# The row of maxima in the long attention body: copied into the operand by VectorE in place of ScalarE

## The edit

In the long body `copy_maxima` moves from ScalarE, where it stood one and two items behind the row (`row_beside`), to VectorE, at the item of the row and the one behind it. ScalarE's addition of a constant becomes VectorE's `tensor_scalar`. The copies of `head_rest` that fall one item behind the row (two of the four for slot 0) now stand behind the row copies. For the first head, the three row copies stand ahead of `owners` and of the copies into slot 1. Short bodies keep their row on ScalarE; what is left out of the diff is the counter `rowed` of VectorE.

```diff
--- before.py
+++ after.py
@@ -1058,16 +1058,6 @@
                         projected.skip(2 * ns)
                         split.skip(2 * ns)
 
-                def copy_maxima(hd, part):
-
-                    for s in part:
-                        c0, cn = spans[s]
-                        act.wait_ge(s_row, rowed.at(s + 1))
-                        nc.scalar.activation(q_hi[SHIFT:SHIFT + 1, hd, c0:c0 + cn], sbk[s % 2][0:1, 0:cn],
-                                             ACT.Identity, bias=raised[0:1, 0:1]).then_inc(s_rowt, 1)
-                    if ns - 1 in part:
-                        rowed.skip(ns)
-
                 def exponential(x, x0):
 
                     s, c0, cn, kt, k, nk = shape.items[x % nx]
@@ -1100,10 +1090,6 @@
                     for g in range(n):
                         exponential(g, x0)
                         beside, i = heads[g // nx][1], g % nx
-                        if beside is not None and i == row_beside(nx) + 1:
-                            copy_maxima(beside, range(0, min(2, ns)))
-                        if beside is not None and i == row_beside(nx) + 2:
-                            copy_maxima(beside, range(2, ns)) if ns > 2 else None
                         for s, at in turns:
                             if at + 2 == g:
                                 high_heads(j, s, turned_bank(s))
@@ -1220,7 +1206,6 @@
                         copy_value(t)
                     high_weights(e, NWP - 1)
                     valued.skip(nt)
-                    copy_maxima(0, range(ns))
                     act.wait_ge(s_given, e + 1)
                     exponentials([(0, 1)], 0, None, (), 1)
                     act.wait_ge(s_scat, 16 * 2 * NT)
@@ -1228,6 +1213,7 @@
                         exponentials([(1, 0), (0, 1)], nx, j, (), j + 2)
                     exponentials([(1, 0), (0, 1)], nx, H // 2 - 2)
                     exponentials([(1, None)], nx, H // 2 - 1, range(QKV_P))
+                    rowed.skip(H * ns)
 
                 nc.scalar.activation(unread[:, :], ident[32:64, 0:1], ACT.Gelu, scale=1.0)
                 act.wait_ge(s_sT, scored.at(0))
...
@@ -2366,6 +2353,16 @@
             def expert_dve(e, shape):
                 spans, nt, nx, np = shape.spans, shape.nt, shape.nx, shape.np
                 ns, nq = len(spans), len(shape.queries)
+                def copy_maxima(hd, part):
+
+                    for s in part:
+                        c0, cn = spans[s]
+                        dve.wait_ge(s_row, rowed.at(s + 1))
+                        nc.vector.tensor_scalar(q_hi[SHIFT:SHIFT + 1, hd, c0:c0 + cn], sbk[s % 2][0:1, 0:cn],
+                                                math.log(RAISE), None, ALU.add).then_inc(s_rowt, 1)
+                    if ns - 1 in part:
+                        rowed.skip(ns)
+
                 def low_chunk(k, pair, bank):
 
                     side, (c0, cn) = k % 2, spans[k // 2]
@@ -2474,17 +2471,24 @@
                         (hd, beside), i = parts[g // nx], g % nx
                         if g == nx:
                             scored_t.skip(nx)
-                        if beside is not None and (before or g >= nx):
-                            if i == 0:
-                                head_high(beside)
-                            for part, at in enumerate(rest_steps(nx, beside)):
-                                if i == at:
-                                    head_rest(beside, part)
+                        copies = beside is not None and (before or g >= nx)
+                        if copies and i == 0:
+                            head_high(beside)
+                        for part, at in enumerate(rest_steps(nx, beside)):
+                            if copies and at == i and at <= row_beside(nx):
+                                head_rest(beside, part)
                         if before and g == 1:
                             normalise_heads(0, nq - 1, 0)
                         if beside is not None:
                             for k in scores_beside(nx, i):
                                 maximum(beside, k)
+                            if i == row_beside(nx):
+                                copy_maxima(beside, range(0, min(2, ns)))
+                            if i == row_beside(nx) + 1 and ns > 2:
+                                copy_maxima(beside, range(2, ns))
+                        for part, at in enumerate(rest_steps(nx, beside)):
+                            if copies and at == i and at > row_beside(nx):
+                                head_rest(beside, part)
                         for s, at in turns:
                             if at + 3 == g:
                                 low_of(s)
@@ -2654,6 +2658,7 @@
                     high_o.skip(H // 2 - 1 + nq)
                     heads.skip(H // 2 - 1 + nq)
                     seconds.skip(H // 2)
+                    rowed.skip(H)
                 else:
                     for p in range(AHEAD // 2, np):
                         for q in range(2):
@@ -2667,6 +2672,7 @@
                         for i in range((t - 1) * nx // (nt - 1), t * nx // (nt - 1)):
                             maximum(0, i)
                     exact.skip(nt)
+                    copy_maxima(0, range(ns))
                     owners(e, nt)
                     head_high(1)
                     for part in range(4):
```

More of the change, by code:

```diff
@@ L2306, in _ @@
             seconds = Tally(dve, "dve_seconds", 0)
+            rowed = Tally(dve, "dve_rowed", 0)
             steps = Tally(dve, "dve_steps", 0)
@@ L2325, in _ @@
             parts = Tally(dve, "dve_parts", 0)
-            counts = [heads, seconds, steps, scored, maxed, scored_t, summed, exact, high_o, normal_o, affine, attn, x1_done, normed,
+            counts = [heads, seconds, rowed, steps, scored, maxed, scored_t, summed, exact, high_o, normal_o, affine, attn, x1_done, normed,
                       turned, gelued, mixed, parts, sides]
```

## What the kernel has to compute

```python
qkv = h @ ipw.T + ipb
q, k, v = jnp.split(qkv, 3, axis=-1)
...
scores = jnp.einsum('htd,hsd->hts', q, k) / jnp.sqrt(jnp.asarray(D, xf.dtype))
scores = jnp.where(mask[None, None, :], scores, NEG)
a = jax.nn.softmax(scores, axis=-1)
o = jnp.einsum('hts,hsd->htd', a, v).transpose(1, 0, 2).reshape(T, E)
o = o @ opw.T + opb
```

## The kernel as it stood

| what | value |
|---|---|
| time, median of 3 runs (lowest to highest) | 1187.31 us (1185.69 to 1190.19) |
| the profiled execution's own time, and its span | 1190.37 us, 1188.7 us |
| busy in the whole span: PE, DVE, ACT, POOL | 962.7, 712.5, 513.9, 498.5 us |
| busy from 716 to 962 us (attention of the long body): PE, DVE, ACT, POOL | 212.92, 145.60, 182.54, 163.20 us |
| granted TensorE clock in that stretch | 0.96 |
| row copies by ScalarE (L1066), 24 in all | 0.45 to 0.68 us each |

### Profiler output for the unedited kernel

The page is one execution under the profiler, slowest core; times in us unless marked ns, Lnnn a source line. Parts: engine busy times, 40 slices in busy tenths (PEclk is TensorE's granted clock), DMA queues, the critical chain, the costliest instruction groups (busy, mean ns, idle before and its releaser), DMA issues.

```text
span 1188.7 us, 24797 instructions
## 1 busy us (share of the span) xinstructions
PE 962.7 (81%) x7212; PEld 563.6 (47%) x7213; DVE 712.5 (60%) x1659; ACT 513.9 (43%) x996; POOL 498.5 (42%) x455
## 2 busy tenths in 40 slices
PE   2888789999944777877788698898988889878784
PEld 1555477888622333433344344454555445534442
DVE  3597635352385586746767465574757458756744
ACT  1300212322433356234563534776768842435641
POOL 2101433453447564113433024665748762315641
PEclk9988899998966897988959798999999999999998
DMA  5392000000255620520105310000000033210011
GB/s 165 92 278 76 2 2 0 0 0 1 104 177 167 171 72 19 193 90 18 55 19 207 113 54 19 1 2 1 2 2 2 20 130 115 84 39 2 1 36 37
DMA packets 34875, 76.25 MB, mean 64 GB/s; under 512 B 8203, under 2 KB 8501, under 8 KB 34474
## 3 DMA queue, kind: packets, MB, share of 16 engines
q1 hardware_dynamic: 26122, 55.91, 15.0%
q0 software_dynamic: 8320, 16.49, 4.4%
q10 hardware_dynamic: 288, 2.10, 0.5%
HBM read 49.06 MB, written 26.70 MB: 64 GB/s over the span
## 4 chain that ended last, share of the span: by engine, by line
PE 57%; issue 13%; DVE 12%; ACT 9%; POOL 5%; DMA 1%; ACTq 1%; DVEq 1%; SPq 1%; POOLq 0%
PE bank L1499 13%; PE bank L1341 9%; PE bank L1381 6%; PE bank L1540 5%; PE bank L1728 4%; POOL p_lo L790 3%; PE bank L1375 2%; PE bank L1635 2%; PE bank L1303 2%; PE bank L1617 2%; PE bank L1585 2%; PE bank L1619 2%; ACT p_all L1081 2%; DVE mx L2576 1%; DVE mx L2420 1%
## 5 line engine op out<-in xcount | busy, mean ns | idle before, releaser
L790 POOL TENSOR_TENSOR p_lo<-p_all,p_hi 128x512 f16<-128x512 f32 (+2 forms) x240 | 255.8, 1083 | 242.5 <-ACT p_all L1081 241.7
L2105 DVE TENSOR_SCALAR oh_src<-iota,edge 125x1250 f16 x178 | 106.1, 596 | 89.6 <-PE bank L1341 86.5
L1078 ACT ACTIVATE p_hi<-bank 128x512 f16<-128x512 f32 (+2 forms) x240 | 132.2, 551 | 39.3 <-PE bank L1769 23.1
L1081 ACT ACTIVATE p_all<-bank 128x512 f32<-128x512 f32 (+2 forms) x240 | 131.9, 550 | 3.7 <-POOL p_lo L790 3.5
L2420 DVE TENSOR_REDUCE mx<-bank 128x1 f32<-128x512 f32 x144 | 89.6, 656 | 44.1 <-PE bank L1585 43.8
L1341 PE MATMUL bank<-oh_src,oh_dst 125*125 x534 | 108.9, 356 | 3.3 <-DVE oh_dst L2107 1.2
L1728 PE MATMUL bank<-hT,w 128*128 128x512 f16 x288 | 78.3, 409 | 14.8 <-ACT t L1139 5.8
L1341 PEld LDWEIGHTS bank<-oh_src,oh_dst 125*125 x534 | 70.0, 142 | 42.0 <-issue 20.7
L1635 PEld LDWEIGHTS bank<-v_hi,p_hi 128*128 128x128 f16 x832 | 50.9, 101 | 81.3 <-ACT p_hi L1078 52.0
L1635 PE MATMUL bank<-v_hi,p_hi 128*128 128x65 f16 x832 | 68.9, 201 | 25.1 <-ACT p_hi L1078 23.8
L1635 PE MATMUL bank<-v_hi,p_lo 128*128 128x65 f16 x832 | 67.9, 199 | 16.4 <-POOL p_lo L790 14.0
(11 more groups left out here) (335 smaller groups left out, 2022.7 us busy)
## 6 DMA issues: line engine op xcount, KB each, us to landing
w_stage<-in_ew_dram SPq DMA_DIRECT2D x40, 512.0 KB, 4.6
lists<-zeros SPq DMA_DIRECT2D x1, 10340.0 KB
x_in<-lists SPq DMA_DIRECT2D x15, 517.0 KB, 6.7
x_mem<-lists SPq DMA_DIRECT2D x3, 1024.0 KB, 6.4
x_mem<-lists SPq DMA_DIRECT2D x1, 2560.0 KB, 10.5
out_dram<-x_mem SPq DMA_DIRECT2D x10, 250.0 KB
table<-rows SPq DMA_DIRECT2D x5, 449.8 KB
big<-in_x_dram SPq DMA_DIRECT2D x10, 224.0 KB
```

Source lines behind the costliest of these rows:

```text
L790: nc.gpsimd.tensor_tensor(p_lo[:, b % NPB, 0:cn], p_all[:, b % NP32, 0:cn], p_hi[:, b % NPB, 0:cn], ALU.subtract).then_inc(s_lo, 1)
L1078: nc.scalar.activation(p_hi[:, b % NPB, 0:cn], stb[b % 2][:, 0:cn], ACT.Exp).then_inc(s_exp, 1)
L1081: nc.scalar.activation(p_all[:, b % NP32, 0:cn], stb[b % 2][:, 0:cn], ACT.Exp).then_inc(s_all, 1)
L2105: nc.vector.tensor_scalar(oh_src[:, bass.ds(slot, 1), i, 0:N].rearrange("p a n -> p (a n)"), iota[:, :], edge[:, 0, i, bass.ds(g, 1)], Non ...
```

## A guess before measuring

No engine was taken as full; what counts is ScalarE's work between two attention items in the long body. Seven steps of 1.2 us, 8.4 us, off 1187.3 gave 1179 us, 8 times in 10 between 1174 and 1184.5.

## Timing with the edit

The edit hardly moved the run time (-0.49%).

The changed kernel took 1186.01 us in the median of 20 runs (1177.04 to 1203.16), the kernel before 1190.34 us in 20 runs (1183.63 to 1201.6). The ratio is 0.9951, with a 95% interval from 0.9929 to 0.9973: 5.8 us less (1190.34 x 0.0049), or 3.2 to 8.5 us by the interval. The ratio leaves out the runs more than 1.5% above the fastest of their kernel, one on each side, so it is not the ratio of the two medians, which lie 4.3 us apart. The three runs first known, with a median of 1187.31 us, were a little fast for this kernel.

A forecast was written before the change was run, and what follows sets the result against it.

The forecast's parts named there:

- The likeliest outcome: Whole kernel: faster by over 0.5%, chance 0.72; within 0.5% had 0.25, slower 0.03.
- the steps of slot 1: Long body, row copies preparing slot 1: off ScalarE, TensorE's 1.57 us wait for an exponential shrinks; 1.2 us gained per step.
- the steps of slot 0: Long body, row copies preparing slot 0: exponentials move up, GpSimd limits; about 1.2 us each, late slot copies costing nothing.
- strongest way to a slower kernel: Slot copies at three times their length delay three heads by 2 us, VectorE's wait takes the rest: 1194 us; slower, 0.03.
- the first head gains nothing: Long body, row ahead of the first head: a serial copy either way, so no gain.
- The level: Starting time of the kernel before, taken as 1187.3 us, from which 8.4 us was subtracted.

## Looking back

### Why the prediction was right in direction and wrong in size

The prediction was that seven steps, in which ScalarE copied a row of maxima between two attention items, would each get 1.2 us shorter, 8.4 us in all, to 1179 us with a range up to 1184.5. The kernel became faster, by 5.8 us (3.2 to 8.5), to 1186.0 us, outside that range. The likeliest outcome, at 0.72, was to be a gain of over 0.5%; the measured gain is 0.49%, with an interval from 0.27 to 0.71%, and lies on that bound.

**The main cause of the gain.** In the four steps that prepare slot 1, the row copies stood between two items on ScalarE and TensorE waited for the exponential behind them. With the copies on VectorE, the four heads that follow such a row fell from 25.47, 26.48, 25.38 and 28.26 us to 24.10, 24.07, 24.06 and 26.32, 7.04 of the 7.1 us by which the long body got shorter in the two profiles. With VectorE copying for slot 1 alone, these heads took 24.22, 24.08, 24.06 and 26.31 us, and the kernel 0.9925 of the time before (0.9891 to 0.9959), which these runs cannot tell from the 0.9951 of the whole change.

**Right, and sized a little low: the steps of slot 1.** The prediction gave each 1.2 us of the 1.57 us for which TensorE stood idle, because ScalarE keeps its part of the next pair's projection and VectorE's part of it (the low chunk) comes behind three row copies. That second reason did not hold: VectorE's part started 2.06 us behind the row's start with the change, and 2.56 before. At a granted clock of 1.00 on both sides the three with the projection gained 1.3 to 1.4 us (25.4 to 24.1), and the last 1.5 us (27.79 with ScalarE's copies, in the kernel that has VectorE copy for slot 0 alone, to 26.32): 5.5 us for a forecast of 4.8. The other 1.6 us that the two profiles show are clock: the kernel before ran two of these heads at 0.94, in 26.48 and 28.26 us where 25.39 and 27.79 are to be had at 1.00 with the same copies.

**Wrong: the steps of slot 0.** The prediction said that the last two slot copies (VectorE's copies of the next head's parts into slot 0), put behind the row copies, would end about when the next head's first scores ask for them, some 3.1 us behind the row, at no cost to the 1.2 us. TensorE did ask at 3.1 us (789.82 less 786.71), but the copies ended at 3.97, and each of the three times TensorE waited 1.09 us. The three heads behind these steps gained 0.30 us together in the two profiles, in place of 3.6. With VectorE copying for slot 0 alone, and the slot copies last, they gained 0.3 to 0.8 us each at equal granted clock, the wait was there three times, and the kernel took 0.9980 of the time before (0.9945 to 1.0016). The term mis-sized is the length of the copies: 0.49 and 0.48 us before, and taken over as such, they measured 1.04 and 0.95 us at their new place, beside GpSimd's differences. The trace before already had such a price: two copies of the same size, at 787.39 and 788.68, just behind the start of GpSimd's differences, took 1.36 and 1.45 us. The prediction had named longer copies only as its strongest way to a slower kernel, at three times the length and with 2 us of delay. With these two copies put back ahead of the row copies, still on VectorE, they took 0.50 and 0.48 us, the wait was gone, and the three heads took 35.69, 35.95 and 23.93 us in place of 37.94, 37.82 and 24.68. Those three ran at a granted clock of 1.00, in place of 0.96, 0.95 and 0.93, so part of this is clock. Against the same heads at 1.00 with ScalarE's row copies, 36.78 us (with VectorE copying for slot 1 alone) and 25.26 us (before), the first and the last are 1.1 and 1.3 us shorter (the middle one has no such counterpart): without the late copies the 1.2 us of the forecast was about right. As a whole that kernel took 0.9934 of the time before (0.9896 to 0.9972), too close to the changed kernel's 0.9951 for these runs to tell.

**Right: the first head gains nothing.** Its row is a serial copy on either engine; from the start of its row of maxima on TensorE to that of the next head's it took 35.57 us before and 35.80 after, both at a granted clock of 0.90.

**The level.** The forecast stood on a median of three runs, 1187.31 us; 20 runs of the same kernel gave 1190.34, 3.0 us more. From there the forecast gain of 8.4 us would have led to 1181.9, and the medians, 4.3 us apart, led to 1186.0. With only one of the two misses, the level or the gain, the time would have lain in the range (1187.31 less 5.8 is 1181.5). The shift of the level is chance and no step of the prediction; the range was too narrow for a kernel whose single runs lie between 1183.63 and 1201.6 us.

**What stays open.** Whether the wait for the slot copy also costs clock. With the copies first, all three heads behind a row of slot 0 ran at 1.00, and with the copies last they ran at 0.96, 0.95 and 0.93 in one profile, but at 1.00, 0.95 and 1.00 in another kernel with the same order there. The split of the measured 5.8 us into time and clock is therefore known for the profiles alone, one of each kernel; the whole times by themselves show the gain of the steps of slot 1, but neither show nor exclude one of the steps of slot 0.

### What to carry to other kernels

When work leaves an in-order engine, look at what its new engine has behind it, and who waits for that: here VectorE's spare time took the row copies for nothing, but two copies pushed behind them became the last thing that the next head waits for. Price a moved instruction, and those that it pushes, by its length at the new place, beside whatever else runs there; a trace of the kernel before may already hold such a length, as it did here. When single runs scatter by more than the change is worth, cut the profile into the repeated stretches, and compare those of equal granted clock.

### What the runs showed of the hardware

The same stretch of work takes two lengths, by the granted clock. The first head, from the start of its row of maxima to that of the next, is the same instructions in the kernel before and in the two in which VectorE copies for one slot alone; it took 35.57 us at a mean granted clock of 0.90, and 33.52 and 33.80 us at 1.00. In the slow parts TensorE stands at the lower of its two levels, 1.2 in place of 2.4 GHz: in the kernel before a 512-column matmul at 784.84 us is recorded with 0.61 us, at a granted clock of 0.50 (784.84 to 786.50), and in the same place (788.90) with 0.39 us, at 1.00, in the kernel with VectorE on slot 1 alone, which runs the same code there. In both TensorE had just stood idle for ScalarE, 0.84 and 0.50 us; the clock fell in one of them only.

Copies from SBUF to SBUF in fp16 took two to three times their length when GpSimd was already at work: 0.49 us alone, 1.04 and 0.95 us while GpSimd worked through four differences from 787.19 to 791.21 with the change, 1.36 and 1.45 us behind the start of GpSimd's differences at 787.25 in the kernel before. Started first, such a copy kept its 0.48 us (780.72 before), and GpSimd's difference that began within it, at 780.80, took 1.40 us, against 1.15 at 779.29. VectorE's row copies, which read PSUM, did not change: three took 1.61 us in each of the eight steps, whether GpSimd worked beside them (from 787.19) or stood idle (763.03, until 764.78), and one of 512 elements cost the same on either engine, at most 0.68 us. The Trainium skill, in "SBUF — State Buffer", section "Who interferes with whom", says that VectorE's copies in a mode with two ports and GpSimd's instructions shut each other out, whichever starts first holding off the other, and that VectorE instructions with at most one SBUF input outside those modes are not touched; the lengths here agree with both halves. By "VectorE: DVE Perf Modes" of the Trainium skill, section "Why PSUM operands drop a tier", such a mode needs both SBUF read ports, so that an operand in PSUM keeps an instruction out of it. No row names the mode that the copies ran in.
